# Pairwise products of field embeddings: stores of 124 pairs from a ring of two parts in place of 62 pairs from a ring of four

### What is the reference?

```python
def _L0_rec_ref(inputs, W):           # inputs (2048, 32, 64), W (496, 64, 64), float32
    F = inputs.shape[1]
    idx_i, idx_j = np.triu_indices(F, k=1)     # 496 pairs i < j
    vi = inputs[:, idx_i, :]
    vj = inputs[:, idx_j, :]
    vidots = jnp.einsum('bpd,pde->bpe', vi, W)
    return vidots * vj                # (2048, 496, 64), float32
```

### What does the change do?

A tile is stored in 4 parts of 124 pairs (4.06 MB) in place of 8 parts of 62 pairs (2.03 MB). The ring has two such parts in place of four, which is the same 248 pairs. The view of y follows STORES. Nothing else differs.

```diff
--- before.py
+++ after.py
@@ -14,9 +14,9 @@
 FILLS = PAIRS // FILL
 PIECE = FILL * D // 2
 SLOTS = 4
-STORES = 8
+STORES = 4
 CHUNK = PAIRS // STORES
-RING = 4
+RING = 2
 X_BUFS = 2
 X_ROW = (F + 1) * D
 HEAD = 17
```

### What does the profiler show before the change?

The page is one execution under the profiler, slowest core; times in us unless marked ns, Lnnn a source line. Parts: engine busy times, 40 slices in busy tenths (PEclk is TensorE's granted clock), DMA queues, the critical chain, the costliest instruction groups (busy, mean ns, idle before and its releaser), DMA issues.

```text
span 696.2 us, 11062 instructions
## 1 busy us (share of the span) xinstructions
PE 550.3 (79%) x3904; PEld 365.6 (53%) x3904; DVE 477.9 (69%) x816; ACT 181.8 (26%) x192; POOL 274.1 (39%) x183
## 2 busy tenths in 40 slices
PE   5696986959869597786969869698796978869880
PEld 3473754627456374654727556374554736546440
DVE  2487775957758587675866768577675876759771
ACT  3241322314123141321413223141221413223110
POOL 1354442444425353342543424443342543424540
PEclk9899897989989899898998989999898998989995
DMA  8999999999999999999999999999999999999996
GB/s 344 428 430 424 431 429 411 410 381 435 406 397 423 385 430 395 435 425 397 404 389 431 426 400 430 396 430 403 411 422 389 425 404 428 430 402 401 425 432 291
DMA packets 22046, 285.14 MB, mean 410 GB/s; under 512 B 2448, under 2 KB 2448, under 8 KB 2960
## 3 DMA queue, kind: packets, MB, share of 16 engines
q1 hardware_dynamic: 22032, 284.96, 98.9%
HBM read 24.90 MB, written 260.05 MB: 409 GB/s over the span
## 4 chain that ended last, share of the span: by engine, by line
issue 52%; POOL 34%; PE 5%; DMA 4%; DVE 2%; POOLq 0%; ACT 0%; DVEq 0%; ACTq 0%; SPq 0%
POOL ring L350 34%; PE psum L218 4%; DMA y<-ring 4%; DVE ring L325 2%; DMA x_sb<-x 1%; PE psum L203 1%; POOLq L347 0%; ACT L293 0%; ACT ring L301 0%; ACT x_t L293 0%; DVEq L98 0%; POOLq L356 0%; DVEq L281 0%; DVEq L272 0%; ACTq L281 0%
## 5 line engine op out<-in xcount | busy, mean ns | idle before, releaser
L325 DVE TENSOR_TENSOR ring<-psum,x_sb 128x256 f32<-128x256 f32 (+15 forms) x816 | 477.9, 652 | 204.2 <-PE psum L218 133.5
L218 PE MATMUL psum<-w_sb,x_t 64*128 64x512 f32 (+7 forms) x2880 | 524.6, 498 | 45.0 <-DVE ring L325 39.6
L350 POOL TENSOR_TENSOR ring<-ring,x_sb 128x1024 f32<-128x1024 f32 (+5 forms) x176 | 273.3, 1568 | 401.9 <-ACT ring L301 401.9
L218 PEld LDWEIGHTS psum<-w_sb,x_t 64*128 64x128 f32 x2880 | 319.1, 198 | 199.3 <-DVE ring L325 124.3
L301 ACT COPY ring<-psum 128x1024 f32<-128x1024 f32 x112 | 113.5, 1013 | 365.6 <-PE psum L218 318.6
L203 PE MATMUL psum<-ident,x_sb 64*128 64x64 f32 x1024 | 55.1, 245 | 82.4 <-DMA x_sb<-x 76.1
L203 PEld LDWEIGHTS psum<-ident,x_sb 64*128 64x128 f32 x1024 | 56.8, 158 | 112.7 <-issue 106.2
L293 ACT COPY x_t<-psum 128x768 f32<-128x768 f32 (+1 forms) x79 | 67.2, 851 | 119.7 <-PE psum L203 117.8
L293 ACT ACT_TABLE_LOAD x1 | 1.3, 1283 | 6.8 <-PE psum L203 6.8
L340 POOL TENSOR_SCALAR_AFFINE_SELECT ident<-ident 128x128 f32<-128x128 f32 x1 | 0.3, 294 | 0.1
L337 POOL MEMSET ident<- 128x128 f32 x1 | 0.2, 205 | 0.3 <-POOLq L372 0.3
## 6 DMA issues: line engine op xcount, KB each, us to landing
y<-ring SPq DMA_DIRECT2D x128, 1984.0 KB, 13.2
x_sb<-x SPq DMA_DIRECT2D x15, 1024.0 KB, 16.1
w_sb<-w SPq DMA_DIRECT2D x4, 1024.0 KB, 12.5
w_sb<-w SPq DMA_DIRECT2D x2, 1280.0 KB, 20.5
w_sb<-w SPq DMA_DIRECT2D x1, 768.0 KB, 7.7
x_sb<-x SPq DMA_DIRECT2D x1, 544.0 KB, 4.6
w_sb<-w SPq DMA_DIRECT2D x1, 512.0 KB, 5.6
x_sb<-x SPq DMA_DIRECT2D x1, 480.0 KB, 6.3
```

The source lines that it names most:

```text
L218: product = nc.tensor.matmul(in_psum(slot, lo, hi), x_t[rows, tile_parity, LEFT[lo] + 1 - h, :], w_sb[rows, col:col + (hi - lo) * D], star ...
L325: last = nc.vector.tensor_tensor(in_ring(lo, hi), in_psum(n % SLOTS, lo, hi), right_factors((half + 1) % X_BUFS, lo, hi), ALU.mult)
L350: last = nc.gpsimd.tensor_tensor(in_ring(lo, hi), in_ring(lo, hi), right_factors((half + 1) % X_BUFS, lo, hi), ALU.mult)
```

### How fast was the old version?

| | before |
|---|---|
| median of three runs | 697.48 us |
| profiled execution | 697.98 us |
| span of its profile | 696.2 us |
| TensorE (PE) busy | 550.3 us, 79% |
| VectorE (DVE) busy | 477.9 us, 69% |
| GpSimd (POOL) busy | 274.1 us, 39% |
| ScalarE (ACT) busy | 181.8 us, 26% |
| packets of the DMA queue, share of 16 engines | 98.9% |
| written to HBM | 260.05 MB, 128 stores of 1984 KB |

### What happened to the run time?

Change in run time: +14.1%.

The changed kernel takes 796.11 us (median of four runs, 795.07 to 796.61) where the kernel before, run beside it, takes 697.33 us. The ratio is 1.1411, 95% interval 1.1395 to 1.1427: 98.8 us slower. The forecast was slower, 862 us in a range of 825 to 895; the direction holds, the size does not.

The account below looks back on a forecast made before the run. Transfers set the pace; dry queue gaps would add 11.3 us per tile, about 179 us over sixteen tiles (the first without store 0's gap), taken as 165 us: 697 + 165 = 862 us, range 825 to 895.

Parts of the forecast that it names:

- the stores would wait for one another: In each tile, stores 0, 1 and 2 can be issued only after their predecessor lands; only store 3 can queue ahead.
- drain of the straddling fill: VectorE's emptying of a fill that touches two ring parts, about 1.3 us in two or three operations, within each dry gap.
- the order and not the size of a transfer costs the time: The change moves the order of stores; a doubled store of 4.06 MB was priced at about 9.5 us, at 427 GB/s.
- The dry gap: Queue empty between dependent stores: 1.3 us drain plus 3.3 us fixed part, 4.6 us less overlap; stores 1 and 2 pay fully.
- the fixed part of a transfer: Transfer time beyond its data: about 3.3 us, from 544 KB landing in 4.6 us where its data need 1.3 us.
- existing slack and a shorter fixed part: Gaps absorb slack that exists now, and a store's fixed part may be shorter; the added time is taken as 165 us, not 179.
- The gap of store 0: Dry gap before a tile's first store: about 2.1 us, as the load of x (1 MB, 2.5 us) covers the rest.

### Why the size of the prediction was wrong, and what held

**The main cause.** The changed kernel took 796.1 us in place of 697.3 because the DMA queue runs dry. Its idle time, in the mean over the sixteen engines, went from 7.7 us to 115.2 us, while its packets took 8.9 us less; the difference is the 98.6 us between the two spans. It runs dry because, with a ring of two parts, three of the four stores of a tile are issued only after the store before them has landed: the last fill (16 pairs) of the part reaches into the other part, which is still being stored, and VectorE writes a fill to the ring whole. In a steady tile the changed kernel's landings are 12.4, 12.4, 12.4 and 10.2 us apart, the short one being store 3, which ends with a fill and is queued ahead. Taking this straddling away gave back 50 of the 99 us; the other 49 have a second cause, below.

**That the stores would wait for one another: right.** The prediction had stores 0, 1 and 2 of a tile wait for the landing of the store before, through fills 7, 15 and 23, which straddle two parts, and store 3 as the exception. The chain of waits shows this cycle: landing, drain of the straddling fill, issue, 1.4 us from the first to the last. With most of VectorE's products left out, its busy time cut from 476.4 to 200.0 us, a refill is shorter but the order stays, and the changed kernel still took 771.5 us.

**That the order and not the size of a transfer costs the time: right, as far as tested.** The prediction priced a store of twice the bytes at twice the data time, without a charge of its own. With the old transfers of 62 pairs, issued two at a time and their ring space freed two at a time, the kernel took 803.2 us. So the loss is in the order, and in that order the larger transfer was some 7 us better. Issuing in pairs alone cost 36 us (733.9 us), freeing in pairs alone 19 us (716.9 us); both together cost 106 us. The kernel with both edits and the one that only freed in pairs ran once each.

**The dry gap: too large by two thirds, and this is the step that failed.** The prediction took 4.6 us for each stretch in which the queue is dry, 1.3 us for the drain and 3.3 us for the fixed part of a transfer. The drain with the issue took 1.4 us. The fixed part is 10.96 us from issue to landing less 9.5 us for 4.06 MB at 427 GB/s, about 1.4 us. A gap is therefore 2.8 us, and the packets of the trace show it directly: all sixteen engines idle for 2.7 us, 0.46 up to a landing, 1.40 up to the next issue and 0.84 up to the first packet. The term that was wrong is the fixed part, 3.3 us for 1.4. The 3.3 us had come from the kernel's first load, 4.6 us for 544 KB, by giving its data the rate of the steady stores. That load ran at the start of the program, in packets of 4352 B, with loads of the weights issued right behind it. Its first packet began 1.0 us after its issue, and the window up to its landing shows in the kernel before

```profile
1.90:5.40 3.50, 0.00 (x0) 0.00 (x0) 0.00 (x0) 0.00 (x0) 0.00 (x0) 1.00 0.89 260
```

that is 260 GB/s in place of 427, and 0.91 MB for a load of 0.56 MB. What was taken for a fixed part was for the most part a slower rate and the bytes of other loads; how much each was is not separated. The prediction took only 14 us off its sum of 179 us for existing slack and a shorter fixed part. The Trainium skill, "DMA: Bandwidth & Descriptors", section "Anatomy of one DMA", fits a transfer issued from GpSimd as 2.0 us plus its bytes at 436 GB/s; an estimate by it for 4.06 MB is 11.3 us, and the trace has 10.96 us for a store issued from SyncE.

**The gap of store 0: expected 2.1 us, measured 0.4 or less.** The load of x behind a tile's last store takes 2.5 us, and the gap that it covers is 2.8 us instead of 4.6. The landing of store 0 came 12.4 us after that of store 3, where x and the store need 2.5 + 9.5 us, and all sixteen engines were idle for 0.2 us. The DMA share was 1.05 in the 1.4 us in which VectorE drained the straddling fill.

**The sum again with these sizes.** Per tile 2 x 2.8 + 0.4 = 6.0 us in place of 11.3, and 96 us for sixteen tiles, beside 98.8 measured. The packets agree: all sixteen engines stood idle at once for 94 us, in 45 gaps, two of 2.7 us and one of 0.2 us in a steady tile, and in the kernel before never for more than 0.15 us between its first and last packet. The tiles are not as even as the sum: over 13 of them a tile grew from 42.1 to 47.8 us, the start, up to the second tile's first store, by 19.4 us in all and the end by 5.5. So that 96 comes so near to 98.8 is in part luck. At the start the queue is far from full. From 30 to 60 us the windows show, in the kernel before,

```profile
30.00:60.00 30.00, 28.57 (x222) 20.03 (x221) 23.48 (x43) 10.29 (x11) 12.77 (x9) 0.94 1.01 428
```

and in the changed kernel

```profile
30.00:60.00 30.00, 23.40 (x169) 17.78 (x167) 15.05 (x25) 8.27 (x9) 9.23 (x6) 0.82 0.69 296
```

a DMA share of 0.69 for 1.01, with TensorE at a granted clock of 0.82.

**What the prediction left out: a second limit behind the first.** It put the whole loss on the straddling fill. Parts cut at fills, 128, 128, 128 and 112 pairs from a ring of 256, take the straddling away and leave two parts of nearly the same size, and that kernel took 746.1 us: 50 of the 99 us come back, 49 stay. With only two parts a store is issued one full refill after a landing. In that kernel the refill took 11.0 us, longer than the store that ran meanwhile lasted, and all sixteen engines were idle for 2.3 us once in a steady tile. Sixteen such stretches would be 37 us, an estimate, of the 42.5 us by which its profiled span is longer than the one before. This second loss is not VectorE's alone: with most of its products left out the kernel with parts cut at fills still took 731.7 us, and in the tile looked at its refill was paced by a TensorE that had stood waiting and ran on at a granted clock of 0.50 to 0.58. Nor does it go when the load of x is issued ahead of the last store in place of behind it: that made the kernel with parts cut at fills slower, 781.0 us, and 738.1 us with most of VectorE's products left out. These three ran once each. How much of the second loss is TensorE's low clock and how much the bare length of the refill was not separated; that none of the four versions with parts cut at fills came below 731 us is what is shown.

### What carries over to other kernels?

A ring is to be judged by what must have landed before the next store can be issued, not by its bytes: if the last piece of work of a part reaches into the next part, with a ring of two parts the next store cannot be issued until the store before it has landed. Cut the parts at the borders of the pieces that fill them, and keep enough parts that one refill, from a landing to the next issue, is shorter than the stores queued meanwhile; with four parts of 62 pairs and the same 248 pairs of SBUF the queue stayed 98.9% busy. When you price a gap in a queue, take the fixed part from a transfer of the same kind that ran alone, or from issue-to-landing less bytes at the steady rate, not from the first load of the program.

### What did the runs show of the hardware that was not expected?

- A store of 4.06 MB into an empty queue took 10.96 us from issue to landing twice in the steady tile shown, and the median over all 64 stores is 11.0 us; about 1.4 us of it is not data: in the gap looked at 0.84 us passed from the issue to the first packet, and 0.46 us from the last packet's end to a landing. The prediction had 3.3 us for that.
- Twice the size of a transfer changed little in itself: the packets of the stores took 616.7 us in place of 614.8. Only in the same order of issues was the half as large one dearer, by 7 us: 803.2 us where the changed kernel took 796.1, with the queue's packets at 686.8 us in place of 679.6.
- TensorE paid twice for a wait. With parts cut at fills and most of VectorE's products left out it was busy for 0.73 us of 6.0 while it waited for x, and its granted clock was then 0.50 for 1.1 us and 0.58 for 6.0 us, in the very stretch in which the next part had to be refilled.
